# Expert jobs: the order of returns and fetches between halves, and two timetables moved by a slot

## The edit

The timetable of half 1 begins a slot sooner (2 instead of 3), and that of half 2 too (0 instead of 1). In half 2 the additions and statistics of the two batches move to the slots -1 and 0, so that the first stands ahead of job 0 of that half, and their two roots on GpSimd are issued behind the fetches of jobs 6 and 10 of the half. With half 1's timetable at 2, no stage lies behind the last slot any more. Of half 1's fetches, the fourth to eleventh now wait until later jobs' returns have been issued: before, they stood behind the jobs 18 to 24, two or one at a time; after, four behind job 22, two behind job 23 and two behind job 24.

```diff
-        IN_LATER = {1: later(3, (17, 18)), 2: later(1, (18, 19))}
-        LAST_SLOT = {0: JOBS, 1: 24, 2: JOBS, 3: JOBS}
+        IN_LATER = {1: later(2, (17, 18)), 2: {**later(0, (18, 19)), 'add x': (-1, 0), 'stats x': (-1, 0), 'root x': (None, None)}}
+        LAST_SLOT = {m: JOBS for m in range(4)}
+        ROOTS_IN_FETCHES = {2 * JOBS + 6: 2, 2 * JOBS + 10: 3}
...
+            if m == 2 and s == 0:
+                between_vector(m, -1)
             mix_vector(J)
             between_vector(m, s)
...
-                    if s == at["apply x"][k]:
-                        norm_apply(2, b)
                     if s == at["add x"][k]:
                         add_vector(0, b)
                     if s == at["stats x"][k]:
                         norm_stats(2, b)
+                    if s == at["apply x"][k]:
+                        norm_apply(2, b)
...
-            return (J - ROWS, max(17 + s // 2, J - 9), max(2 * JOBS - 1, J - 9), max(3 * JOBS - 3 + s // 2, J - 9))[m]
+            behind = (17, 17, 18, *[JOBS - 1] * 4, JOBS, JOBS, JOBS + 1, JOBS + 1)
+            if m == 1 and s < len(behind):
+                return behind[s]
+            return (J - ROWS, J - 9, max(2 * JOBS - 1, J - 9), max(3 * JOBS - 3 + s // 2, J - 9))[m]
...
                     gather_pool(fetched)
+                    if fetched in ROOTS_IN_FETCHES:
+                        norm_root(2, ROOTS_IN_FETCHES[fetched])
```

## The computation

```python
x = x + attn_a(layernorm(x), W)
x = x + ffn(layernorm(x), gate_w, expert_bias, w1, w2, w3)
x = x + attn_b(layernorm(x), Wi, Wf, Wg, conv_i, conv_f, g_norm_weight, Wo)
x = x + ffn(layernorm(x), gate_w, expert_bias, w1, w2, w3)

# ffn, for every token: two of eight experts by softmax score plus bias
scores = softmax(xf @ gate_w.T)
_, sel = top_k(scores + expert_bias, 2)
routed = xf[token_idx] * top_scores_sorted[:, None]
h = silu(routed @ w1[e]) * (routed @ w3[e])      # 128 -> 352
out[token_idx] += h @ w2[e]                      # 352 -> 128

# attn_b: i, f are projected, convolved causally over 4 tokens, then
h_t = f_t * h_{t-1} + i_t
o = o_rec * rsqrt(mean(o_rec**2) + eps) * g_norm_weight * silu(g_raw)
out = o @ Wo
```

## Where the time went without the edit

| | before |
|---|---|
| median of 3 runs | 546.01 us (544.21 to 546.87) |
| the profiled execution | 541.2 us, span 539.4 us |
| TensorE matmuls (PE), busy | 427.0 us, 79% of the span |
| VectorE (DVE), ScalarE (ACT), GpSimd (POOL), busy | 62%, 62%, 58% |
| one fetch (L1479), 92 of them | 979 ns on GpSimd, 2.8 us from issue to landing |
| one return (L1487), 92 of them | 1023 ns on GpSimd, 2.4 us to landing |
| load of `yb` (L1500), 8 of them | 4.7 us to landing |

### Its profile

How to read it: one execution, slowest core, us unless ns; L and a number is a source line. 1 busy time by engine, 2 the same in 40 slices (tenths; PEclk the granted TensorE clock), 3 DMA queues, 4 the chain that set the end, 5 groups by cost and what they waited for, 6 DMA issues and landing times. The chain is left out here.

```text
span 539.4 us, 11424 instructions
## 1 busy us (share of the span) xinstructions
PE 427.0 (79%) x3806; PEld 321.1 (60%) x3822; DVE 333.2 (62%) x800; ACT 333.9 (62%) x624; POOL 311.6 (58%) x333
## 2 busy tenths in 40 slices
PE   3777798768779666788898799885699895699990
PEld 2444576546657455567676577774467774477770
DVE  5979888958966899252661377746377747142111
ACT  2495699788886867656754366555266466255550
POOL 5344484673663245866647577733667862567771
PEclk9896898989888689999999999997699998899996
DMA  6343353344348820212401312212311112142324
GB/s 156 85 113 82 88 127 61 94 86 93 83 96 255 159 81 9 55 45 45 116 33 50 118 39 45 36 30 97 122 32 45 38 37 98 35 148 63 54 52 127
DMA packets 36371, 43.50 MB, mean 81 GB/s; under 512 B 5876, under 2 KB 31276, under 8 KB 36292
## 3 DMA queue, kind: packets, MB, share of 16 engines
q1 hardware_dynamic: 30428, 30.70, 21.6%
q0 software_dynamic: 5888, 12.07, 9.2%
HBM read 25.91 MB, written 15.86 MB: 77 GB/s over the span
## 5 line engine op out<-in xcount | busy, mean ns | idle before, releaser
L1487 POOL DMA_INDIRECT token_out<-ysb,id_out x92 | 94.1, 1023 | 73.6 <-ACT ysb L1646 50.1
L1136 POOL TENSOR_TENSOR PP<-PP,E 128x512 f32<-128x512 f32 x64 | 82.5, 1291 | 82.6 <-ACT PP L1089 82.2
L1706 DVE TENSOR_TENSOR hid<-silu,ps 128x352 f32<-128x352 f32 x92 | 47.8, 519 | 112.5 <-PE ps L1568 80.6
L1089 ACT ACTIVATE PP<-A,feps 128x1024 f32<-128x1024 f32 x80 | 92.3, 1154 | 26.6 <-DVE A L1022 26.4
L1022 DVE TENSOR_SCALAR A<-ps 128x1024 int32<-128x1024 int32 x80 | 95.7, 1218 | 19.9 <-PE ps L921 19.1
L1479 POOL DMA_INDIRECT tiled<-scaled_rows,id_in x92 | 90.1, 979 | 26.5 <-issue 21.7
L1547 ACT ACTIVATE turned<-ps 128x512 f32<-128x512 f32 (+2 forms) x104 | 56.9, 547 | 63.7 <-PE ps L1535 59.6
L1565 PE MATMUL ps<-room,turned 128*128 x184 | 75.3, 492 | 13.0 <-ACT silu L1639 10.9
L1581 PE MATMUL ps<-room,turned 128*128 x552 | 80.5, 283 | 2.5 <-ACT ysb L1646 2.2
L1581 PEld LDWEIGHTS ps<-room,turned 128*128 128x128 f32 x552 | 71.2, 197 | 4.7 <-issue 4.3
L1568 PE MATMUL ps<-room,turned 128*128 x184 | 71.6, 472 | 0.0
(11 more groups left out here) (223 smaller groups left out, 635.5 us busy)
## 6 DMA issues: line engine op xcount, KB each, us to landing
parts<-room SPq DMA_DIRECT2D x32, 128.0 KB, 2.4
scaled_rows<-xT SPq DMA_DIRECT2D x8, 512.0 KB, 2.7
yb<-token_out SPq DMA_DIRECT2D x8, 512.0 KB, 4.7
QS<-parts SPq DMA_DIRECT2D x21, 192.0 KB
KS<-parts SPq DMA_DIRECT2D x21, 192.0 KB
room<-in_L_ffn_w_dram SPq DMA_DIRECT2D x2, 1408.0 KB, 9.3
tiled<-scaled_rows,id_in POOLq DMA_INDIRECT x92, 2.8
token_out<-ysb,id_out POOLq DMA_INDIRECT x92, 2.4
```

The lines of the kernel that those rows point to most:

```text
L1089: a.activation(PP[:, G % 2, 2 * p:2 * p + 2, :].rearrange("p k t -> p (k t)"), A[:, U % 3, :], ACT.Square, bias=feps[:, G // NG:G // NG + ...
L1136: g.tensor_tensor(w, w, E[:, hh % 4, :], MUL).then_inc(s_PD, 1)
L1487: g.indirect_dma_start(yr_d[m], bass.IndirectOffsetOnAxis(ap=id_out[:, m % 2, s:s + 1], axis=0), ysb[:, J % OUTS, :], None).then_inc(s_ret ...
L1706: v.tensor_tensor(hid[:, J % 2, 0:HID], silu[:, J % 2, :], ps[:, BK_B + J % 2, 0:HID], MUL).then_inc(s_hid, 1)
```

## Expected

TensorE was taken to carry 79% of the span, with the change acting on waits at the seams between the halves. The terms -2.5 + 1.0 + 0.5 gave about -1 us, so 545.0 us, range 539.5 to 549.5.

## Measured

Slower: a run takes 1.1% more time than it did.

The kernel became slower: 551.56 us median of 10 runs (549.25 to 555.52) against 545.81 us for the kernel before (542.33 to 550.29), a ratio of 1.011 with a 95% interval of 1.0068 to 1.0152, or 5.75 us by the medians.

The account below looks back on a forecast made before the run.

Parts of the forecast that it names:

- a gain of 2.5 us at the seam of halves 0 and 1: First seam: returns ahead of most fetches end the wait before the addition; net of two stalls, 2.5 us gained.
- a late root: Half 2: its second root, behind more fetches, may hold the next application for half a microsecond.
- 1.0 us at the seam of halves 1 and 2: Second seam: matmuls that make identifiers stand ahead of the drain, which must follow the comparisons; 1 us lost.
- late rows: First seam: the fetch for the third job behind the seam slips about 5 us, a stall estimated at 1.0 us.
- A second stall: First seam: half 1's root, ahead of two fetches, waits for statistics and takes 1.41 us; a stall of about 2 us.
- The strongest way to the other side: Both middle halves: roots waiting ahead of fetches starve TensorE, 2 us more each; drain 2.5 us instead of 1.0; 550 us.

## Looking back

### Why the prediction was wrong

It forecast 545.0 us, some 1 us under the kernel before; 551.56 us were measured, 5.75 us above it and outside the range of 539.5 to 549.5. All three terms of its sum missed: a gain of 2.5 us at the seam of halves 0 and 1 that did not come, 0.5 us for a late root that cost 2.4 us or more, and 1.0 us at the seam of halves 1 and 2, where about 2.3 us were lost.

**The main cause, mis-sized: the second root of half 2.** The prediction saw that this root would stand behind more fetches and gave it half a microsecond. In the trace its statistics are ready at 395.0 us and it starts at 403.31, because the two last fetches ahead of it each stand behind a return, and the first of those waits 2.81 us for a job's result. VectorE idles 4.82 us, TensorE 2.88. With the root issued two fetches sooner and nothing else changed, the stretch from the product of job 3 of half 2 to that of job 7 took 15.20 us instead of 19.97, and the kernel went from 1.011 to 1.0045 times the kernel before: 3.5 us of the 5.75 by the ratios, 2.4 by the medians, with intervals that overlap at their ends. With only half 2's part of the change, the same move took it from 1.0077 (1.0049 to 1.0104) to 0.9976 (0.9952 to 1.0000), clear of the noise. The mechanism was named and its size was wrong: the prediction counted the fetches, but not the returns between them and the wait of the first.

**The step that failed: a gain of 2.5 us at the first seam, of halves 0 and 1.** The prediction let the returns go out early, took away the addition's wait of 5.6 us, and charged 1.0 us for late rows. The returns and the addition came out as said (idle before the addition 0.31 us). But its sum had nothing for a fetch that takes longer to land than usual. The fetch that is issued 0.2 us behind the load of `yb` landed 5.4 us after its issue, against a median of 2.8, and TensorE stood 2.10 us for it and 0.66 us for the rows of the job before, 2.76 us in place of the 1.0. With the new order of fetches alone the stretch from the last product of half 0 to that of job 6 of half 1 took 25.60 us against 25.59, and the kernel 1.0021 times the time before (0.9985 to 1.0058): nothing gained. A second stall, from the first root of half 1 ahead of the fetches of jobs 7 and 8, was forecast at 2 us and measured at 1.14.

**The drain at the second seam, of halves 1 and 2, mis-sized.** That the identifiers' matmuls would stand ahead of the draining jobs and wait for the comparisons was right; it was put at 1.0 us. TensorE waits 1.26 and 1.12 us there, and the last job's six matmuls then take 1.65 us at a granted clock of 0.50 instead of 0.93 at 1.00. With these stages put back behind the drain, beside the sooner root, the first row of half 2 came 2.3 us sooner. The time of that kernel, 1.0027 (0.9995 to 1.0059), can't be told from the 1.0045 with the sooner root alone, so this is shown in the trace and not by the times.

**A cost that the prediction did not have, and that stays open: the clock after the second seam.** TensorE is granted 0.50 of its clock in the 5.2 us from the first row of half 2 in every trace here. With the new fetch order alone the next 5.2 us have 0.97, with half 1's sooner timetable as well 0.50. The Trainium skill's page "TensorE: Matmul & The Clock Gate", section "What's actually happening", names two levels of this clock, 1.2 and 2.4 GHz; the trace agrees, with 0.50 and values close to 1.00. From the issue of the load of `yb` to the product of job 3 it is 15.64 us with that timetable and 14.46 without, so at most some 1.2 us, and 14.88 in the changed kernel. The lower clock does not belong to half 1's part alone: with half 2's part alone the next 5.2 us have 0.57, and 0.58 with its root sooner, in a kernel that is not slower than before. Why the lower level lasts longer was not isolated; what the records show ahead of it is a first stretch with less work, 3.75 us instead of 4.34.

So half 1's part of the change alone cost 0.69% (0.41 to 0.97) and half 2's alone 0.77% (0.49 to 1.04). Their sum, 1.46%, is above the 1.1% of both together; the intervals allow for that (by the medians the parts cost 0.59% each, and both 1.05%), and how the two losses overlap stays open.

**The strongest way to the other side** came to 550 us, near the time measured, and mostly by luck. It was told as roots that wait ahead of fetches and starve TensorE of rows. In half 1 that stall was 1.14 us. In half 2 it was the reverse: a root that was ready waited behind returns and fetches. Its other part, a drain of 2.5 us instead of 1.0, was close to the 2.3 us that the trace shows.

### What to carry to other kernels

Before moving a short instruction behind others in an in-order queue, list what each instruction ahead of it waits for, above all the ones that wait for a result of the job loop; here two fetches more meant two returns more, and a root that started 8.3 us after its statistics instead of 1.15. When an early transfer is started to save a wait, look at which small transfers the next jobs need at the same moment, since they may land late by as much as was saved. And stages that an engine can do while a pipeline drains may be worth leaving there, though another engine would have them sooner: here that was 2.3 us in the trace, which the times do not confirm.

### What the runs showed of the hardware that was not expected

A fetch of 128 rows lands 2.8 us after its issue as the median, but 5.4 and 5.5 us when it was issued 0.2 us behind the two 512 KB loads of `yb`. The fetch 1.1 us ahead of those loads took 2.6 to 2.7 us in the new order, and 3.9 us at the first seam of the kernel before. The effect fades with the distance: at the second seam of the kernel before, fetches issued 0.55, 1.81, 3.06 and 4.31 us behind the load landed after 5.3, 4.2, 3.1 and 2.6 us, the first three of them 5.9 to 6.2 us after the load's issue. The Trainium skill's page "DMA: Bandwidth & Descriptors", section "SWDGE vs HWDGE vs iDMA", states that the transfers of GpSimd and those of the other queues feed different queues inside the same engines, which take turns between them. The trace agrees in so far as the fetch was slowed without being in the queue of the load; no run here took the load away, so that it is the cause is read from the landings alone.

A late row and a lower clock went together: with half 1's part alone TensorE did 0.6 us less work in the stretch after the second seam and stood 0.60 us for the second job's row, and it then ran 5.2 us more at 0.50 of its clock. That one brings the other was not tested.
